# Setup work moved into attention's block, and scans and output products over 2048 elements instead of 1024

## The diff under test

The setup block is gone. Its loads are issued at the head of attention's block (x first, w_1 and w_2 behind the first loads, four small ones from ScalarE's queue), and its arithmetic is spread over attention's steps: the bias matmuls into steps 0 and 1, most VectorE operations before step 0, at steps 1 and 2 and near the end; the scaling of w_1 and the copy into `sel` move from VectorE to GpSimd. Temporary tiles live in tiles that attention does not use yet.

In the scan layer one scan and one output product now cover two groups (128 x 2048 elements). The drive product still covers one group, reads PSUM as before, and writes its result to a new SBUF tile `driven_by`, from which the scan reads. `u_row` waits for the drive product two groups back and not for a scan. The rings of decays, h and hc have 3 double tiles (before: 4, 8 and 8 single ones). GpSimd writes the first group's drive into the first half of `driven_by[0]`.

```diff
-        setup(nc, dram, d, c, banks)
         attention(nc, dram, d, c, banks)
...
         @block.sync
         def _(sp):
+            sp.dma_start(neg_a, dram["a_log"]).then_inc(s["p_a_log"], 16)
             sp.dma_start(x_in[0][:, :, :], rows(dram["x"], 0)).then_inc(x_loaded[0], 16)
+            sp.dma_start(c["consts"][:, :], dram["consts"]).then_inc(s["p_consts"], 16)
+            sp.dma_start(e_vec[:, :], dram["e_vec"]).then_inc(s["p_e_vec"], 16)
             sp.dma_start(x_in[1][:, :, :], rows(dram["x"], STEP)).then_inc(x_loaded[1], 16)
-            steps(sp, sp_step)
+            sp.dma_start(b_1, dram["b_1"]).then_inc(s["p_expert"], 16)
+            sp.dma_start(conv_rows, dram["conv_w"]).then_inc(s["p_scan"], 16)
+            sp.dma_start(c["w_c"][:, :], dram["w_c"]).then_inc(s["p_scan"], 16)
+            sp.dma_start(c["w_1"][:, :], dram["w_1"]).then_inc(s["p_expert"], 16)
+            steps(sp, sp_step, -1, 1)
+            sp.dma_start(c["w_2"][:, :], dram["w_2"]).then_inc(s["p_later"], 16)
+            sp.dma_start(c["w_dt"][:, :], dram["w_dt"]).then_inc(s["p_later"], 16)
...
         @block.tensor
         def _(pe):
-            steps(pe, pe_step)
+            pe.wait_ge(s["p_consts"], 16)
+            one(pe, pe_step, -1)
+            pe.wait_ge(s["p_small"], 64)
+            one(pe, pe_step, 0)
+            steps(pe, pe_step, 1, PAIRS + 2)
...
         @block.scalar
         def _(act):
+            act.dma_start(c["vec"][:, :], dram["vec"]).then_inc(s["p_small"], 16)
+            act.dma_start(c["w_a"][:, :], dram["w_a"]).then_inc(s["p_small"], 16)
+            act.dma_start(c["rows"][:, :, :], dram["rows"]).then_inc(s["p_small"], 16)
+            act.dma_start(c["cent"][:, :], dram["cent"]).then_inc(s["p_small"], 16)
...
         @block.gpsimd
         def _(pool):
-            steps(pool, pool_step)
+            pool.wait_ge(s["p_small"], 64)
+            pool.wait_ge(s["p_scan"], 32)
+            for tap in range(TAPS):
+                pool.tensor_tensor(c["w_conv"][:, tap, :], conv_rows[:, tap, :], c["w_in"], ALU.mult).then_inc(s["p_pool"], 1)
+            steps(pool, pool_step, -1, 4)
+            pool.wait_ge(s["p_bias"], 1)
+            pool.wait_ge(s["p_expert"], 32)
+            for e in range(E):
+                pool.tensor_scalar(c["w_1"][:, e * F:(e + 1) * F], c["w_1"][:, e * F:(e + 1) * F],
+                                   e_vec[:, e:e + 1], None, ALU.mult).then_inc(s["p_pool"], 1)
+                one(pool, pool_step, 4 + e)
...
-        RING = 8
+        RING, TWOS = 3, NS // 2
...
-        decay = [sb(f"decay{n}", [P, 2, 2, T]) for n in range(4)]
-        h = [sb(f"h{n}", [P, 2, STEP]) for n in range(RING)]
-        hc = [sb(f"hc{n}", [P, 2, STEP]) for n in range(RING)]
+        decay = [sb(f"decay{n}", [P, 4, 2, T]) for n in range(RING)]
+        h = [sb(f"h{n}", [P, 4, STEP]) for n in range(RING)]
+        hc = [sb(f"hc{n}", [P, 4, STEP]) for n in range(RING)]
+        driven_by = [sb(f"drive{n}", [P, 4, STEP]) for n in range(2)]
...
-        drive_0 = sb("drive_0", [P, 2, STEP])
...
-                since(pe, s["n_h"], first + n - 1)
+                since(pe, s["n_dbx"], driven(u, n - 4 if n % NS == 2 else n - 2))
...
                 dve.wait_ge(s["n_u"], driven(u, n))
-                dve.tensor_tensor(pair_of(BD[n % 2]), pair_of(BD[n % 2]),
+                to = driven_by[(first + n) // 2 % 2]
+                dve.tensor_tensor(to[:, 2 * (n % 2):2 * (n % 2) + 2, :], pair_of(BD[n % 2]),
                                   b_rep[p if n < NS else q][:, :].unsqueeze(1).to_broadcast([P, 2, STEP]), ALU.mult).then_inc(s["n_dbx"], 1)
 
-            def scan(n):
+            def scan(m):
+
                 if not states:
                     return
-                dve.wait_ge(s["n_da"], 2 * first + (2 * n + 2))
-                if n == 0:
+                at = TWOS * u + m
+                dve.wait_ge(s["n_da"], 2 * first + (4 * m + 4))
+                if m == 0:
                     dve.wait_ge(s["n_first"], k - 1)
-                else:
-                    dve.wait_ge(s["n_dbx"], driven(u, n))
-                since(dve, s["n_hc"], first + n - (RING - 1))
-                dve.tensor_tensor_scan(flat(h[n % RING]), decay[n % 4].rearrange("p i b t -> p (i b t)"),
-                                       BD[n % 2] if n else flat(drive_0), 0.0, ALU.mult, ALU.add).then_inc(s["n_h"], 1)
-
-            for n in range(NS):
-                scan(n)
-                drive(n + 1)
+                dve.wait_ge(s["n_dbx"], driven(u, 2 * m + 1))
+                since(dve, s["n_hc"], 2 * (at - RING + 1))
+                dve.tensor_tensor_scan(flat(h[at % RING]), decay[at % RING].rearrange("p i b t -> p (i b t)"),
+                                       flat(driven_by[at % 2]), 0.0, ALU.mult, ALU.add).then_inc(s["n_h"], 2)
+
+            for m in range(TWOS):
+                scan(m)
+                drive(2 * m + 2)
+                drive(2 * m + 3)
...
-            def product(n):
+            def product(m):
+
                 if not states:
                     return
-                if n == 0:
+                at = TWOS * u + m
+                if m == 0:
                     pool.wait_ge(s["b_c"], k - 1)
-                pool.wait_ge(s["n_h"], u * NS + n + 1)
-                since(pool, s["n_y"], 8 * u + ((n - RING) // 2 + 1))
-                pool.tensor_tensor(hc[n % RING][:, :, :], h[n % RING][:, :, :], c_rep[p][:, :].unsqueeze(1).to_broadcast([P, 2, STEP]),
-                                   ALU.mult).then_inc(s["n_hc"], 1)
+                pool.wait_ge(s["n_h"], 2 * at + 2)
+                since(pool, s["n_y"], at - RING + 1)
+                pool.tensor_tensor(hc[at % RING][:, :, :], h[at % RING][:, :, :], c_rep[p][:, :].unsqueeze(1).to_broadcast([P, 4, STEP]),
+                                   ALU.mult).then_inc(s["n_hc"], 2)
```

More of the change, by code:

```diff
@@ L48 @@
 EXP_LN = "natural_log_exp_and_others"
+READ = 9 + 1 + 2
 BIG = 1e30
@@ L148, in split3 @@
     chain(dve.tensor_copy(dst[96:96 + rows], rest))
[L151 to L274, removed]
-            dve.wait_ge(s["su_b2"], 16 * E)
-            split3(dve, chain, b_2[:, :], c["b2_split"], hi[:, :], rest[:, :], mid[:, :], E * FC)
-            dve.wait_ge(s["su_b1_in"], 16)
-            split3(dve, chain, b_r[:, :], c["b1_split"], hi[:, :], rest[:, :], mid[:, :], E * FC)
@@ L311, in attention @@
             r_dve r_hot r_neg r_exp r_rank r_pos r_slot r_passed r_sent0 r_sent1
-            t_dve t_blank t_table t_pad""")
+            t_dve t_blank t_table t_pad
+            p_a_log p_consts p_small p_e_vec p_expert p_scan p_later p_blank p_bias p_turned p_b1 p_b1_out p_b1_in p_b2 p_dve p_pool p_act""")
         sb = lambda name, shape, dtype=fp32: ctx.enter_context(nc.sbuf_tensor(name, shape, dtype))
@@ L389, in attention, with early @@
         before = sb("before", [1, ETILES])
+        hi = sb("p_hi", [E * FC, P], bf16)
+        mid = sb("p_mid", [E * FC, P], bf16)
+        spare, at = g.rearrange("p c t -> p (c t)"), [0]
+        def early(rows, width):
+            at[0] += width
+            return spare[0:rows, at[0] - width:at[0]]
+        e_vec = sb("e_vec", [P, 2 * E])
+        above = sb("above", [P, 1])
+        lnb_eye = early(P, E * E).rearrange("p (a b) -> p a b", a=E)
+        neg_a = early(P, DHV * NS).rearrange("p (f n) -> p f n", f=DHV)
+        of_eight = c["y_sel"][:, 0, 0:8]
+        a_rows = early(P, DHV * NS * 8).rearrange("p (f n e) -> p f n e", f=DHV, n=NS)
+        conv_rows = early(P, TAPS * DI).rearrange("p (t e) -> p t e", t=TAPS)
+        b_1 = early(E, F)
+        b_2, b_r, rest = (rot_b[0:E * FC, n * P:(n + 1) * P] for n in range(3))
         FA, FB, M, RING, AV = banks[0], banks[1], banks[2], banks[3:7], banks[7]
@@ L493, in back, with bias, turned @@
                 last.then_inc(s["s_tr"], 1)
+            def bias(first, last):
+                for e in range(first, last):
+                    ins = pe.matmul(AV[0:E, :], lnb_eye[:, e, :], c["w_1"][:, e * F:(e + 1) * F], start=e == 0, stop=e == E - 1)
+                if last == E:
+                    ins.then_inc(s["p_bias"], 1)
+            def turned():
+                group_of = c["ones_blk"].rearrange("p (g e) -> p g e", e=8)[:, :, 0]
+                for hf in range(DHV):
+                    ins = pe.matmul(RING[3][:, hf * NS:(hf + 1) * NS], a_rows[:, hf, :, :].rearrange("p n e -> p (n e)"), group_of,
+                                    start=hf == 0, stop=hf == DHV - 1, skip_group_check=True)
+                ins.then_inc(s["p_turned"], 1)
             def up(n):
@@ L506, in pe_step @@
                 project(FB, c["w_gate"], s["f_gate"])
+            if k == 1:
+                bias(3, E)
             if tail:
@@ L546, in pe_step @@
                 weigh(7, k - 2, p)
+            if k == 1:
+                pe.wait_ge(s["p_dve"], READ)
+                pe.wait_ge(s["p_b1"], 1)
             if scores:
@@ L583, in pe_step @@
                 back(0, k - 1)
```

(129 more changed lines are left out.)

21 lines of the change are left out of this document (20 added, 1 removed).

## The program it belongs to

```python
xv = silu(causal_depthwise_conv(x @ W_in, conv_w) + conv_b)
ssm = xv @ W_x                                   # dt_raw (8), Bp (16), Cp (16)
delta = softplus(dt_raw @ W_dt + b_dt)
A = -exp(A_log)
dA = exp(delta[..., None] * A)
dBx = delta[..., None] * Bp[:, :, None, :] * xv[..., None]
h_t = dA_t * h_(t-1) + dBx_t                     # associative_scan over time
y = einsum('bldn,bln->bld', h, Cp) + xv * D
return y @ W_out
```

## Baseline

| | |
|---|---|
| time, median of 3 runs | 2207.84 us (2206.42 to 2220.14) |
| profiled execution: own time, span | 2214.93 us, 2213.2 us |
| busy over the span: PE, DVE, ACT, POOL | 84%, 77%, 67%, 53% |
| busy from 1000 to 1900 us (scan layer): PE, DVE, ACT, POOL | 769.0, 785.3, 563.9, 776.9 us |
| output products on POOL (line 1838), 256 | 629.5 us busy, mean 2471 ns |
| scans on DVE (line 1820) that read PSUM, 240 | 548.5 us busy, mean 2285 ns |
| drive products on DVE (line 1808), 240 | 289.9 us busy, mean 1208 ns |
| DVE in the middle of the scan layer | a scan starts every 3.50 us (1503.17, 1506.67) |

### Profiler output for the unedited kernel

How to read it: one execution, slowest core, us unless ns; L and a number is a source line. 1 busy time by engine, 2 the same in 40 slices (tenths; PEclk the granted TensorE clock), 3 DMA queues, 4 the chain that set the end, 5 groups by cost and what they waited for, 6 DMA issues and landing times. The chain is left out here.

```text
span 2213.2 us, 37734 instructions
## 1 busy us (share of the span) xinstructions
PE 1850.8 (84%) x12596; PEld 954.7 (43%) x12597; DVE 1705.3 (77%) x3548; ACT 1478.0 (67%) x2916; POOL 1162.8 (53%) x717
## 2 busy tenths in 40 slices
PE   2699999999998649983988888888888888757996
PEld 0366666666666339971322222222222222113453
DVE  4778778778765336770599999999999999966876
ACT  0688888888887327762566666666666666446776
POOL 0212322222221115872688999999999999850001
PEclk7899999999999759995889999999999999888998
DMA  4000110110110112211010111111111100004432
GB/s 156 25 20 26 36 40 26 35 40 25 31 35 21 35 35 67 87 62 53 25 30 25 35 34 35 34 35 35 34 35 35 35 30 30 20 26 113 108 84 76
DMA packets 104014, 97.73 MB, mean 44 GB/s; under 512 B 9184, under 2 KB 86160, under 8 KB 103456
## 3 DMA queue, kind: packets, MB, share of 16 engines
q1 hardware_dynamic: 96480, 77.15, 12.4%
q0 software_dynamic: 6784, 18.10, 2.4%
q10 hardware_dynamic: 576, 0.28, 0.0%
HBM read 46.39 MB, written 28.13 MB: 34 GB/s over the span
## 5 line engine op out<-in xcount | busy, mean ns | idle before, releaser
L1838 POOL TENSOR_TENSOR hc<-h,c_rep 128x1024 f32<-128x1024 f32 x256 | 629.5, 2471 | 93.0 <-DVE h L1820 92.0
L1820 DVE TENSOR_TENSOR_SCAN h<-decay,bank 128x1024 f32<-128x1024 f32 x240 | 548.5, 2285 | 22.4 <-issue 0.9
L1710 ACT ACTIVATE decay<-bank,neg_a_r 128x510 f32<-128x510 f32 x512 | 323.0, 684 | 261.5 <-PE bank L1596 261.2
L1582 PE MATMUL bank<-u_in,sel_rows 32*128 32x512 f32 x960 | 292.8, 686 | 99.7 <-DVE h L1820 99.6
L1596 PE MATMUL bank<-delta,sel_rows 32*128 32x512 f32 x1024 | 345.2, 689 | 1.4 <-ACT decay L1710 1.4
L1808 DVE TENSOR_TENSOR bank<-bank,b_rep 128x1024 f32<-128x1024 f32 x240 | 289.9, 1208 | 23.9 <-PE bank L1582 23.9
L1045 POOL DMA_INDIRECT rows_in_dram<-row,idx x64 | 63.0, 985 | 310.5 <-DVE row L1018 295.9
L642 ACT ACTIVATE es<-bank 128x384 f32<-128x384 f32 x512 | 209.0, 499 | 21.9 <-PE bank L466 21.8
L1582 PEld LDWEIGHTS bank<-u_in,sel_rows 32*128 32x128 f32 x960 | 77.3, 193 | 281.2 <-DVE h L1820 207.7
L1611 PE MATMUL bank<-hc,y_sel 128*32 128x512 f32 x1024 | 148.1, 654 | 0.8 <-POOL hc L1838 0.8
L1618 PE MATMUL bank<-xpad,w_conv 128*128 128x512 f32 x256 | 132.3, 633 | 2.9 <-ACT xc L1758 1.4
(11 more groups left out here) (338 smaller groups left out, 4171.1 us busy)
## 6 DMA issues: line engine op xcount, KB each, us to landing
r_tw<-r_o_t SPq DMA_DIRECT2D x96, 128.0 KB, 2.3
xvs<-xv SPq DMA_DIRECT2D x16, 512.0 KB, 2.9
u_wide<-u_rep_dram SPq DMA_DIRECT2D x32, 256.0 KB, 3.7
xs<-rows_in_dram SPq DMA_DIRECT2D x72, 68.0 KB
w<-in_w_dram SPq DMA_DIRECT2D x2, 2048.0 KB
front<-in_x_dram SPq DMA_DIRECT2D x16, 256.0 KB
xlb_dram<-front SPq DMA_DIRECT2D x16, 256.0 KB
xlb_m<-xlb_dram SPq DMA_DIRECT2D x16, 256.0 KB
```

Source lines behind the costliest of these rows:

```text
L1582: last = pe.matmul(BD[n % 2][:, i * STEP:(i + 1) * STEP], sel[at:at + 32, r, :], u_in[p if n < NS else q][at:at + 32, hf, :], start=True, ...
L1710: act.activation(decay[n % 4][:, i, :, 1:], seq(DL[i])[:, :, 1:], ACT.Exp, scale=c["neg_a_r"][:, hf, g:g + 1]).then_inc(s["n_da"], 1)
L1820: dve.tensor_tensor_scan(flat(h[n % RING]), decay[n % 4].rearrange("p i b t -> p (i b t)"), BD[n % 2] if n else flat(drive_0), 0.0, ALU.mu ...
L1838: pool.tensor_tensor(hc[n % RING][:, :, :], h[n % RING][:, :, :], c_rep[p][:, :].unsqueeze(1).to_broadcast([P, 2, STEP]), ALU.mult).then_i ...
```

## Measured

Run time went up by 17.2%.

| | before | after |
|---|---|---|
| time, median of 10 runs | 2213.28 us | 2593.79 us |
| profiled execution, span | 2213.2 us | 2598.8 us |
| busy over the span: PE, DVE, ACT, POOL | 84, 77, 67, 53% | 77, 81, 57, 56% |

The ratio is 1.1723, 95% interval 1.1698 to 1.1747: the kernel became 380 us slower. The direction was forecast, but the time lies 3.8 us above the range.

A forecast was written before the change was run, and what follows sets the result against it. GpSimd was taken to bound the scan stage at 1243 us, holding VectorE back through rings of three. From 2208 us, plus 340 for this, plus 5 for coarser ends, minus 33 for setup: 2520 us, range 2420 to 2590.

The forecast's parts named there:

- Reading the mechanism out of the old trace: Scan stage: GpSimd stands nearly still while VectorE reads two SBUF operands, read from long products around 16 SBUF-fed scans.
- The rival: Scan stage: long products have another cause, GpSimd keeps 2.31 us, VectorE gains 38 us; 2137 us, chance of faster 0.05.
- the price of one meeting: Scan stage: 1.8 us more GpSimd time for each of 256 scans, 782 to 1243 us, adding 340 us.
- coarser ends: Scan stage: ends made coarser by the larger units cost about 5 us.
- The setup term: Kernel start: loading x first removes most of the 42 us setup stage, 33 us off.
- The gain of longer scans: Scan stage: longer scans save VectorE perhaps 0.3 us in 7.0, worth nothing if GpSimd holds it back.

## Afterwards

### Why the prediction got the direction and missed the size

**Main cause, shown.** In the changed kernel the scans read both operands, decays and drive, from SBUF, and such a scan does not run at the same time as a GpSimd operation on SBUF; whichever began first finishes, and the other waits. 128 scans took 989.9 us of VectorE where 128 x 4.42 us = 566 us would do: 424 us of waiting inside the scans, against a kernel that became 380 us slower. With only the drive result moved from PSUM to SBUF, units and rings as they were, the old kernel took 2615.8 us instead of 2216.5. Cutting only GpSimd's products to a quarter in the changed kernel brought it from 2593.79 to 2250.26 us. With drive and scan alone put back (PSUM, 1024 elements) and the products of 2048 kept, the 240 PSUM-fed scans took 2.285 to 2.290 us beside products of 4.53 us, and the kernel 2271.63 us.

The Trainium skill states this in "SBUF — State Buffer", section "SBUF: two separate sides": VectorE and GpSimd share one pair of SBUF ports, an instruction of VectorE with two SBUF inputs needs it against a GpSimd operation that reads SBUF, and whichever starts first holds it for its whole length. This case agrees but for some tenths of a microsecond at the ends: 8.44 us for a scan that came second, 6.47 us instead of 2.34 for a GpSimd operation that came second. Its section "Who interferes with whom" adds that an instruction with at most one SBUF input, outside the two-port modes, does not contend; the 240 PSUM-fed scans of 2.285 to 2.290 us beside GpSimd's products agree.

**Reading the mechanism out of the old trace: right.** It rested on 16 of 256 scans, the only ones fed from SBUF, and on the products around them, up to 4.293 us where 2.358 is the median. The rival, that the long products had another cause and the kernel would end at 2137 us, fell with the old kernel whose drive alone was moved to SBUF: 2615.8 us.

**The step that failed: the price of one meeting, and who pays it.** The prediction spread the excess of the old products over the 16 scans, took 1.8 us for each 1024 elements, and let only GpSimd pay, so that GpSimd would be busy all the time and hold VectorE back. That gave 1243 us for the stage; it took 1307. The time beyond GpSimd's 782 us of undisturbed work is 525 us, 4.1 us for a double scan where 3.6 were assumed. The stage grew by 403 us, not 340 and 5 for coarser ends: 58 us of the 74 by which the kernel took longer than the 2520 us forecast.

The price was there to be read more exactly. Only 15 of the 16 scans met a GpSimd operation (the first, at 1073.32, had none beside it), and each lengthened one product, to between 4.267 and 4.293 us. That is 1.91 to 1.94 us over the median, 28.8 us in all; the 26 us came from a busy time in which neighbours that overlap count once. In the middle of the old scan layer:

```profile
1468.62 2.34 POOL L1838 TENSOR_TENSOR hc<-h,c_rep 128x1024 f32<-128x1024 f32 x1
...
1470.84 2.28 DVE L1820 TENSOR_TENSOR_SCAN h<-decay,drive 128x1024 f32<-128x1024 f32 x1
...
1471.00 4.28 POOL L1838 TENSOR_TENSOR hc<-h,c_rep 128x1024 f32<-128x1024 f32 x1
```

With 1.92 us the same sum gives 1274 us. What it still lacks is the other side of the rule, which was not in the prediction at all: VectorE waits too. In the old kernel its SBUF-fed scan was always issued in the last 0.15 us of a product (here at 1470.84, the product ending at 1470.96) and never took over 2.292 us, so the trace of before showed one half of a symmetrical rule. In the changed kernel the other half ruled: no output product was longer than 4.56 us, a side operation that came second lost 6.47 - 2.34 = 4.13 us, nearly the scan's whole 4.4 us, and a scan that came second 8.44 - 4.42 = 4.02 us. GpSimd was busy for 1080 of the 1307 us; VectorE, busy for 1258 of them, stayed the engine that sets the pace.

**The setup term: right.** 33 us were taken off; the scan layer began 35.3 us earlier, and the setup move alone made the kernel 32 us faster (2184.86 against 2216.5 us).

**The last stage: not foreseen.** 15.3 us more from the last product to the end. From its first load to the end the stage took 235.8 us instead of 222.9, at a mean granted clock of 0.87 instead of 0.91. In single profiled executions of the other kernels it took 224.0 us at 0.90 (products cut to a quarter), 231.6 at 0.89 (setup move alone, fast scans) and 232.5 at 0.88 (drive moved to SBUF in the old kernel, slow scans, old setup). The time goes with the granted clock, but neither the slow scans nor the moved setup is shown to be what lowers it. This stays open.

**The gain of longer scans: too high.** 0.3 us per double group was assumed. With the products cut to a quarter, scans of 2048 elements that met nothing were followed by the next one after 6.87 us at the median instead of 7.00: 0.13 us, or 17 us in 128. So there was little to win.

**What coarser units cost.** With products of 2048 elements and rings of three, but scans of 1024 and the drive in PSUM, the kernel took 2271.63 us, 87 us above the one with the setup move alone. The two large terms are 55 us of the same exclusion, at the one SBUF-fed scan of each step, which now meets a product of 4.5 us (6.54 us at the median instead of 2.28), and 31 us of VectorE waiting for GpSimd's late first drive. The prediction put coarser ends at 5 us. What coarse products cost in the changed kernel itself, where every scan meets GpSimd, was not measured.

### What to carry to other kernels

Before an operand of a VectorE instruction moves from PSUM to SBUF, count its SBUF inputs and look at what GpSimd does beside it: if there are two and GpSimd is busy, price the stage as the sum of GpSimd's work and these instructions, and not as the larger. Here that is 782 + 566 = 1348 us, 3% above the measured 1307. The few instructions of a kernel that already have the new form show it, in the durations of the other engine's instructions around them; divide the excess by the meetings that took place, and assume that the wait can fall on either side. The wait itself appears as a longer busy time and not as idle (only who needs the late result is seen idle), so compare the minimum with the median of a group.
